# Moving the statistics of a running sum from VectorE to ScalarE in a convolution block

## The chip, the cores and the metric

The kernel runs on one core of a Trainium2 chip. The metric is the device time of one launch in microseconds (us). Before the change it is 3136.35 us, the median of three runs from 3134.98 to 3144.19 us.

## The reference

Two layers on x of 4 x 256 x 56 x 56, all in fp32. Layer 0 is a ResNeXt-like block in which every path has a batch norm of its own; layer 1 is full self-attention over the 3136 pixels of an image.

```python
y = einsum('bchw,kc->bkhw', x, w1) + b1;  y = relu(bn(y, g1, be1))        # 256 -> 128
y = grouped_conv3x3(y, w2, groups=32) + b2;  y = relu(bn(y, g2, be2))
y = y.reshape(B, 32, 4, H, W)
y = einsum('bphxy,pch->bpcxy', y, w3) + b3                                 # 32 paths, 4 -> 256 each
y = relu(bn_paths(y, g3, be3))
s = sum(y, axis=1) + x
x = bn(s, g4, be4)                    # mean and variance of s per channel, over batch and pixels
q, k, v = Wq x, Wk x, Wv x
out = gamma * (v softmax(q^T k)^T) + x
```

The change concerns the mean and the variance of `s` in the last batch norm of layer 0.

## The kernel before

Channels lie on partitions: 256 channels are two halves of 128. An image's 3136 pixels are seven pieces of 448 (`CHUNK`); with four images there are 28 chunks (`NALL`), numbered n = 4 j + b. The kernel has these stages: the first convolution, its batch norm, the grouped convolution, its batch norm, the setup of the path weights (scale and bias of `bn_paths` are folded into `path_w`), then the **paths stage** (about 350 to 1017 us), and the attention (about 1027 us to the end).

In the paths stage, for each chunk, each of the 32 paths is a product of two matmuls (a half each) of 98 rows x 448 columns into two PSUM banks, and ReLU of it is added to the chunk's running sum in SBUF, `sums[b]`, a buf of [128, 2, 448] fp32. Eight banks make a ring of four slots (`PAIRRING`). The order is written out by hand:

- PE goes through periods of 32 positions. Position p uses slot p mod 4 and must wait until the product of position p - 4 has been read. Positions 1, 4, 8, 11, 14, 17, 20, 24, 27 and 30 of period m (`BY_ACT`) belong to ACT and to chunk m. The other 22 belong to DVE: the first four (`SHIFT`) to DVE's row m - 2, the rest to row m - 1.
- ACT (`relu_chunk`, L717) takes ReLU of its ten products of a chunk, PSUM to one of four `act_out` buffers in SBUF. "Relu k" below is its k-th, from 0.
- POOL (`sum_chunk`, L607) adds these ten to the chunk's sum, beginning with x (`x_again`). Before it writes the buffer of chunk n it waits until chunk n - 4 has been stored (`s_stored`) and its statistics taken (`s_stats`).
- DVE (`row`, L958) adds relu of the other 22 products with one scalar_tensor_tensor each, straight from PSUM. Its row r holds the second half of chunk r - 1 and the first half of chunk r in turns; its first item on chunk r waits for POOL's last add on it. Chunk 0 is all DVE's.
- After item 5 of row r (`STATS_AFTER`), DVE takes the statistics of chunk r - 2 with two bn_stats, one per half (`chunk_stats`, L940).
- SP stores a complete sum to `s_spill` in DRAM, then loads the next products' inputs (`staged`, twelve DMAs) and x.

After the last row DVE takes chunk 27's statistics, then per half: bn_aggr over all 28 chunks (L833), var + eps (L834), ACT's root (L727), reciprocal, scale and bias (L837 to L840). `bn4_ready` then lets the attention's loads begin. `link(...)` makes DVE wait for its own instruction before it goes on.

Of the kernel before, what the change touches and what calls it, by code (L numbers as in the profile page):

```python
# [15 lines left out]
ALU = mybir.AluOpType  # L16
ACT = mybir.ActivationFunctionType
# [31 lines left out]
SUMS = 4  # L49
SHIFT = 4  # L50
STATS_AFTER = 5
FIRST_STEADY = 4

# [42 lines left out]
def sums_after(row, at):  # L97

    if isinstance(row, int) and row == 0:
        return N_DVE - ALONE + at + 1  # L100
    if isinstance(row, int) and row == NALL:
        return row * N_DVE + at // 2 + 1
    return row * N_DVE + at + 1
# [13 lines left out]
def conv_attention_kernel(nc, x, w1, b1, g1, be1, w2, b2, g2, be2, w3, b3, g3, be3, g4, be4,  # L117
# [9 lines left out]
    def place(name, shape, dtype=F32, at=None):  # L127

        size = 4
        for n in shape[1:]:  # L130
            size *= n
        offset = cursor[0] if at is None else at
        if at is None:
            cursor[0] += (size + 31) // 32 * 32
        return nc.alloc_sbuf_tensor_at(name, list(shape), dtype, offset=offset)
# [11 lines left out]
    def c1(name, n=1):  # L147
        if name not in col:
            col[name] = (sum(w for _, w in col.values()), n)
            assert sum(w for _, w in col.values()) <= 64  # L150
        at, w = col[name]
        return vec[:, at:at + w]
# [50 lines left out]
            for i in range(SUMS + ACTRING)]  # L203
    assert bufs_at + (len(bufs) + 4) * wide <= l0_end
    sums, act_out = bufs[:SUMS], bufs[SUMS:]
    x_again = [place(f"x_again{i}", [PART, HALVES, CHUNK], at=spare[i]) for i in range(2)]

# [34 lines left out]
    def sem(name):  # L243
        return nc.alloc_semaphore(name)
# [109 lines left out]
    pool_added = sem("pool_added")  # L354
    s_stats = sem("s_stats")
    s_stored = [sem(f"s_stored{i}") for i in range(SUMS)]
    bn4_ready = sem("bn4_ready")

    xp_loaded = [sem(f"xp_loaded{i}") for i in range(2)]
# [34 lines left out]

    def chunk_of(b, j):
        return y_raw[:, b, bass.ds(j * CHUNK, CHUNK)]

    def padded(t, b, row, rows, left):
        return t[:, b, bass.ds(row, rows), left:left + IMG]
# [10 lines left out]
    with nc.Block() as block:  # L410
# [152 lines left out]
        def _(pool):  # L563
# [34 lines left out]
            def sum_chunk(j, b):  # L598
                n = j * BATCH + b
                pool.wait_ge(s_stored[b], 16 + 16 * j)  # L600
                pool.wait_ge(s_stats, 2 * n + 2)
                pool.wait_ge(x_again_in[b % 2], (j * 2 + b // 2 + 1) * 16)
                for k in range(N_ACT):
                    pool.wait_ge(act_read, n * N_ACT + k + 1)
                    if k:
                        pool.wait_ge(pool_added, ACTRING + n * N_ACT + k)
                    pool.tensor_tensor(sums[b][:, :, :],  # L607
                                       act_out[(b * N_ACT + k) % ACTRING][:, :, :],
                                       (sums[b] if k else x_again[b % 2])[:, :, :],
                                       ALU.add).then_inc(pool_added, 1)  # L610
# [37 lines left out]
        def _(act):  # L648
            A = act.activation

            def root(k):

                act.wait_ge(var_ready, k + 1)

            for free, n in ((y1_stored, BATCH), (y2_stored, BATCH), (y2_turned, BATCH),
                            (act_read, N_ACT), (s_evac, ONE), (o_evac, ONE)):
                act.sem_inc(free, n)
            act.wait_ge(w1_loaded, 2 * 16)
            with act.Fori(0, NCH) as j:  # L660
# [47 lines left out]
                  scale=groups[rows, p * HDIM:p * HDIM + 1]).then_inc(path_w_low, 1)  # L708

            def relu_chunk(j, b):
                n = j * BATCH + b
                for k, p in enumerate(BY_ACT):
                    act.wait_ge(z_act_done, n * N_ACT + k + 1)
                    act.wait_ge(pool_added, n * N_ACT + k + 1)
                    s = 2 * (p % PAIRRING)
                    A(act_out[(b * N_ACT + k) % ACTRING][:, :, :], ps[:, s:s + 2, 0:CHUNK],  # L717
                      ACT.Relu).then_inc(act_read, 1)

            for b in range(1, BATCH):  # L720
                relu_chunk(0, b)
            with act.Fori(1, NCH) as j:
                for b in range(BATCH):
                    relu_chunk(j, b)
            for k in range(HALVES):
                root(3 + k)
                A(c1(f"sd4_{k}"), c1(f"var4_{k}"), ACT.Sqrt).then_inc(sd_ready, 1)  # L727

            act.wait_ge(bn4_ready, 1)  # L730
# [59 lines left out]
        def _(dve):  # L790
# [10 lines left out]

            for free, n in ((y1_split, BATCH), (y2_t_ready, BATCH), (dve_read, N_DVE - ALONE),
                            (s_stats, 2 * BATCH), (proj_lo, USLACK), (sub_done, ONE),
                            (lo_done, ONE)):
                dve.sem_inc(free, n)

# [125 lines left out]
            dve.sem_inc(path_w_ready, 1)  # L933

            def chunk_stats(c, slot):

                dve.wait_ge(dve_read, sums_after(c + 1, N_DVE - 1))
                for k in range(HALVES):
                    dve.bn_stats(stats_at(k, c), sums[slot][:, k]).then_inc(s_stats, 1)  # L940

            def row(r, like):

                for d, c, i in row_items(like):
                    pos = [q for q in range(PATHS) if q not in BY_ACT][(d + SHIFT) % N_DVE]
                    s, acc = 2 * (pos % PAIRRING), sums[c % SUMS][:, :, :]
                    dve.wait_ge(z_dve_done, sums_after(r, d))  # L947
                    if i == 0 and like:
                        dve.wait_ge(pool_added, ACTRING + (r + 1) * N_ACT)
                    elif i == 0:  # L950
                        dve.wait_ge(x_again_in[0], 16)
                    elif like == 0:
                        dve.wait_ge(dve_read, sums_after(0, d - 1))
                    elif d == 1:
                        dve.wait_ge(dve_read, sums_after(r - 1, N_DVE - 2 if like > 1 else ALONE - 1))
                    else:
                        dve.wait_ge(dve_read, sums_after(r, d - 2))
                    dve.scalar_tensor_tensor(acc, ps[:, s:s + 2, 0:CHUNK], 0.0,  # L958
                                             acc if i or like else x_again[0][:, :, :],
                                             ALU.max, ALU.add).then_inc(dve_read, 1)  # L960
                    if d == STATS_AFTER and like >= 2:
                        chunk_stats(r - 2, (like - 2) % SUMS)

            row(0, 0)
            row(1, 1)
            with dve.Fori(0, NCH - 1) as j:
                for b in range(BATCH):
                    row(j * BATCH + b + 2, b + 2)
            for r in range(NALL - 2, NALL + 1):
                row(r, r)  # L970
            chunk_stats(NALL - 1, (NALL - 1) % SUMS)
            dve.wait_ge(s_stats, 2 * BATCH + NALL * HALVES)
            for k in range(HALVES):
                bn_coefs(k, stats[:, k].rearrange("p n s -> p (n s)"), c1("g4", 2)[:, k:k + 1],
                         c1("be4", 2)[:, k:k + 1], c1("scale4", 2)[:, k:k + 1],
                         c1("bias4", 2)[:, k:k + 1], c1(f"var4_{k}"), c1(f"sd4_{k}"), 3 + k,
                         mean_var[:, k])
            dve.sem_inc(bn4_ready, 1)

# [394 lines left out]
```

## Time and profile before

| | |
|---|---|
| median of the runs | 3136.35 us |
| the profiled execution | 3138.0 us |
| its span, first to last instruction | 3136.2 us |
| mean granted TensorE clock | 0.927 of full |
| busy PE, DVE, ACT, POOL | 90%, 76%, 52%, 47% |
| paths stage | about 350 to 1017 us |
| from the last sum to `bn4_ready` | 1017.13 to about 1022.7 us |

A timeline merges equal instructions that follow each other closely into one row with their count. Buffer numbers are left out, so `buf<-buf,buf` is an add in SBUF on `sums` and `act_out`.

### The profile page before, as it was taken

What the parts mean: (1) busy time and instruction counts of PE and PEld (TensorE: products, weight loads), DVE (VectorE), ACT (ScalarE), POOL (GpSimd) and SP (SyncE); (2) the same over time, 40 slices, a digit from 0 to 9 for tenths busy, and PEclk for the clock granted to TensorE, in tenths of its full rate; (3) what the DMA queues carried; (4) which work ended last, traced back from release to release, by engine and by line L of the source; (5) the groups of instructions that cost most, each with busy time, mean ns of one, the idle gap of its engine ahead of it and who ended that gap; (6) DMA issues with size and microseconds to landing.
All of it is one profiled execution on the core that took longest, in us unless ns stands there. A gap on an engine that the chain in (4) does not pass through costs nothing.

```text
span 3136.2 us, 48804 instructions
## 1 busy us (share of the span) xinstructions
PE 2820.2 (90%) x12817; PEld 2371.9 (76%) x12817; DVE 2388.0 (76%) x3537; ACT 1619.3 (52%) x2848; POOL 1475.5 (47%) x1000
## 2 busy tenths in 40 slices
PE   7996488888887799999799999979999988999997
PEld 3885355555654689999589999868999977898995
DVE  4318799999999577777757777775777786677787
ACT  4214233333341456666546666654666655566664
POOL 3000599999994034454404454431444451244455
PEclk8998688888886899999899999989999999999999
DMA  6000222222220200001100010020000001000010
GB/s 183 0 0 0 73 62 74 70 66 76 63 73 31 72 1 18 18 18 34 58 21 1 18 35 18 18 78 1 14 22 18 18 30 66 1 18 18 18 35 18
DMA packets 78323, 114.08 MB, mean 36 GB/s; under 512 B 18466, under 2 KB 75106, under 8 KB 78178
## 3 DMA queue, kind: packets, MB, share of 16 engines
q1 hardware_dynamic: 78210, 112.72, 11.9%
q8 instruction: 53, 0.87, 0.1%
q14 instruction: 60, 0.49, 0.1%
HBM read 66.61 MB, written 25.69 MB: 29 GB/s over the span
## 4 chain that ended last, share of the span: by engine, by line
PE 71%; DVE 12%; issue 12%; ACT 2%; DMA 1%; SPq 1%; POOL 1%; DVEq 1%; ACTq 0%; POOLq 0%
PE ps L1114 70%; DVE buf L958 6%; DVE p_lo L1039 2%; DVE stats L940 1%; DMA x_ring<-in_x 1%; ACT xp_f L738 1%; POOL p_sum L634 1%; PE ps L1306 0%; SPq L419 0%; ACT p_hi L773 0%; DVEq L947 0%; DVE xp_hi L800 0%; ACT y_raw L690 0%; DVE p_f L1086 0%; DVE path_w L251 0%
## 5 line engine op out<-in xcount | busy, mean ns | idle before, releaser
L634 POOL TENSOR_TENSOR p_sum<-p_f,p_sum 128x448 f32<-128x448 f32 (+1 forms) x644 | 769.0, 1194 | 662.6 <-DVE p_lo L1039 658.2
L1114 PE MATMUL ps<-staged,path_w 98*128 98x448 f32 x1792 | 572.7, 465 | 125.9 <-DVE buf L958 85.9
L958 DVE SCALAR_TENSOR_TENSOR buf<-ps,buf 128x896 f32<-128x896 f32 x625 | 630.6, 1084 | 4.4 <-PE ps L1114 0.9
L1114 PEld LDWEIGHTS ps<-staged,path_w 98*128 98x128 f32 x1792 | 386.3, 237 | 312.1 <-DVE buf L958 244.2
L1032 DVE TENSOR_TENSOR row_max<-ps,row_max 128x448 f32<-128x448 f32 (+1 forms) x644 | 399.2, 620 | 249.8 <-ACT scores L761 249.8
L1114 PE MATMUL ps<-p_hi,v_hi 128*128 128x448 f32 (+1 forms) x1400 | 533.1, 381 | 49.6 <-DVE p_lo L1039 49.4
L773 ACT ACTIVATE p_hi<-p_f 128x448 fp32r<-128x448 f32 (+1 forms) x700 | 404.2, 577 | 333.8 <-PE ps L1114 327.7
L1039 DVE TENSOR_TENSOR p_lo<-p_f,p_hi 128x448 fp32r<-128x448 f32 (+1 forms) x700 | 540.3, 773 | 3.3 <-ACT p_hi L773 1.2
L607 POOL TENSOR_TENSOR buf<-buf,buf 128x896 f32<-128x896 f32 x243 | 512.5, 2109 | 54.2 <-ACT buf L717 36.7
L1114 PE MATMUL ps<-xq_hi,t_hi 128*128 (+1 forms) x1400 | 530.3, 379 | 5.1 <-DVE v_lo L1005 5.1
L1114 PE MATMUL ps<-p_lo,v_hi 128*128 128x448 f32 (+1 forms) x1400 | 517.9, 370 | 0.0
L1114 PE MATMUL ps<-p_hi,v_lo 128*128 128x448 f32 (+1 forms) x1400 | 517.5, 370 | 0.0
L1114 PE MATMUL ps<-xq_lo,t_hi 128*128 (+1 forms) x1400 | 513.8, 367 | 0.0
L1114 PE MATMUL ps<-xq_hi,t_lo 128*128 (+1 forms) x1400 | 513.6, 367 | 0.0
L767 ACT ACTIVATE p_f<-p_f 128x448 f32<-128x448 f32 (+1 forms) x700 | 397.9, 568 | 182.9 <-DVE p_f L1086 172.7
L1086 DVE TENSOR_TENSOR p_f<-scores,ps 128x448 f32<-128x448 f32 (+1 forms) x700 | 424.1, 613 | 69.9 <-POOL p_sum L634 60.8
L717 ACT ACTIVATE buf<-ps 128x896 f32<-128x896 f32 x270 | 247.9, 918 | 400.7 <-PE ps L1114 378.4
L761 ACT ACTIVATE scores<-ps 128x448 f32<-128x448 f32 (+1 forms) x700 | 376.8, 538 | 120.5 <-PE ps L1114 84.9
L1114 PEld LDWEIGHTS ps<-p_hi,v_hi 128*128 128x128 f32 (+1 forms) x1400 | 266.7, 190 | 108.1 <-DVE p_lo L1039 66.5
L634 POOL TENSOR_TENSOR p_sum<-p_f 128x448 f32<-128x448 f32 x28 | 32.3, 1154 | 605.6 <-DVE p_lo L1039 605.6
L1114 PEld LDWEIGHTS ps<-xq_hi,t_hi 128*128 128x128 f32 (+1 forms) x1400 | 261.4, 187 | 37.3 <-issue 11.3
L1114 PEld LDWEIGHTS ps<-xq_lo,t_hi 128*128 128x128 f32 (+1 forms) x1400 | 261.3, 187 | 32.6 <-issue 8.6
(146 smaller groups left out, 3038.1 us busy)
## 6 DMA issues: line engine op xcount, KB each, us to landing
xq_f<-s_spill SPq DMA_DIRECT2D x30, 448.0 KB, 4.5
x_ring<-in_x SPq DMA_DIRECT2D x28, 448.0 KB, 4.3
staged<-y_hi SPq DMA_DIRECT2D x224, 56.0 KB, 1.9
x_again<-in_x SPq DMA_DIRECT2D x28, 448.0 KB, 3.4
s_spill<-buf SPq DMA_DIRECT2D x28, 448.0 KB, 3.2
x_res<-s_spill SPq DMA_DIRECT2D x28, 448.0 KB, 4.1
out<-o_buf SPq DMA_DIRECT2D x28, 448.0 KB, 2.7
xp_f<-s_spill SPq DMA_DIRECT2D x12, 896.0 KB, 5.0
```

Source lines behind the costliest of these rows:

```text
L607: pool.tensor_tensor(sums[b][:, :, :], act_out[(b * N_ACT + k) % ACTRING][:, :, :], (sums[b] if k else x_again[b % 2])[:, :, :], ALU.add). ...
L634: pool.tensor_tensor(p_sum[0:m, :], p_f[0:m, i % FRING], (p_f[0:m, 0] if i == 1 else p_sum[0:m, :]), ALU.add)\
L717: A(act_out[(b * N_ACT + k) % ACTRING][:, :, :], ps[:, s:s + 2, 0:CHUNK], ACT.Relu).then_inc(act_read, 1)
L738: A(xp_f[q % 2][:, k, 0:w], xp_f[q % 2][:, k, 0:w], ACT.Identity, bias=c1("bias4", 2)[:, k:k + 1], scale=c1("scale4", 2)[:, k:k + 1])\
L761: A(scores[0:m, i], ps[0:m, i % SRING, 0:CHUNK], ACT.Copy).then_inc(s_evac, 1)
L767: A(p_f[0:m, i % FRING], p_f[0:m, i % FRING], ACT.Exp).then_inc(exp_done, 1)
L773: A(p_hi[0:m, i % PRING], p_f[0:m, i % FRING], ACT.Copy).then_inc(hi_done, 1)
L958: dve.scalar_tensor_tensor(acc, ps[:, s:s + 2, 0:CHUNK], 0.0, acc if i or like else x_again[0][:, :, :], ALU.max, ALU.add).then_inc(dve_re ...
L1032: dve.tensor_tensor(row_max[0:m, :], ps[0:m, i % SRING, 0:CHUNK], scores[0:m, 0] if i == 1 else row_max[0:m, :], ALU.max)\
L1039: dve.tensor_tensor(p_lo[0:m, i % PRING], p_f[0:m, i % FRING], p_hi[0:m, i % PRING].bitcast(F32), ALU.subtract)\
L1086: dve.tensor_tensor(p_f[0:m, i % FRING], scores[0:m, i], ps[0:m, BANK_MAX, 0:CHUNK], ALU.subtract)\
L1114: return nc.tensor.matmul(out, lhsT, rhs, start=start, stop=stop)
```

## The change

DVE no longer takes the statistics of each chunk. ACT takes, of each half of each chunk, the sum of (s + shift) and of (s + shift) squared, by an Identity and a Square ACTIVATE with `accum_out`, whose elementwise output goes to a tile that nobody reads (`dull`). The shift is minus the mean of chunk 0, which DVE takes once, in row 2 (`shift_by_first`). The four moments of chunk n - 3 stand in ACT's order behind relus 3, 4, 5 and 6 of chunk n; those of the last three chunks stand behind the last relu. POOL's wait on `s_stats` counts four per chunk instead of two. At the end DVE adds up the 28 partial sums of both halves at once and forms variance, scale and bias for both halves in one chain, with a single root.

```diff
+MOMENTS_AFTER = (3, 4, 5, 6)
+    dull = place("dull", [PART, CHUNK], at=l0_base + PATHS * CIN * 4 + 2 * BLOCKS * CHUNK * 4)
...
-                pool.wait_ge(s_stats, 2 * n + 2)
+                pool.wait_ge(s_stats, 2 * HALVES * (n + 1))
...
+            def moment(c, slot, step):
+                k, q = divmod(step, 2)
+                if step == 0:
+                    act.wait_ge(shift_ready, 1)
+                    act.wait_ge(dve_read, sums_after(c + 1, N_DVE - 1))
+                act.wait_ge(s_stats, 2 * HALVES * (SUMS + c) + step)
+                A(dull[:, :], sums[slot][:, k], ACT.Square if q else ACT.Identity,
+                  bias=c1("shift4", 2)[:, k:k + 1], accum_out=stats_of(k, c)[:, q:q + 1])\
+                    .then_inc(s_stats, 1)
...
                       ACT.Relu).then_inc(act_read, 1)
+                    if k in MOMENTS_AFTER and (not isinstance(n, int) or n >= 3):
+                        moment(n - 3, (b - 3) % SUMS, MOMENTS_AFTER.index(k))
...
-            for k in range(HALVES):
-                root(3 + k)
-                A(c1(f"sd4_{k}"), c1(f"var4_{k}"), ACT.Sqrt).then_inc(sd_ready, 1)
+            for c in range(NALL - 3, NALL):
+                for step in range(2 * HALVES):
+                    moment(c, c % SUMS, step)
+            root(3)
+            A(c1("sd4", 2), c1("var4", 2), ACT.Sqrt).then_inc(sd_ready, 1)
...
-            def chunk_stats(c, slot):
-
-                dve.wait_ge(dve_read, sums_after(c + 1, N_DVE - 1))
+            def shift_by_first():
+
+                dve.wait_ge(dve_read, sums_after(1, N_DVE - 1))
                 for k in range(HALVES):
-                    dve.bn_stats(stats_at(k, c), sums[slot][:, k]).then_inc(s_stats, 1)
+                    link(dve.bn_stats(stats_at(k, 0), sums[0][:, k]))
+                    link(dve.bn_aggr(mean_var[:, k], stats_at(k, 0)))
+                link(dve.tensor_scalar(c1("shift4", 2), mean_var[:, :, 0], -1.0, None, ALU.mult))
+                dve.sem_inc(shift_ready, 1)
...
-                    if d == STATS_AFTER and like >= 2:
-                        chunk_stats(r - 2, (like - 2) % SUMS)
+                    if d == STATS_AFTER and like == 2:
+                        shift_by_first()
...
-            chunk_stats(NALL - 1, (NALL - 1) % SUMS)
-            dve.wait_ge(s_stats, 2 * BATCH + NALL * HALVES)
-            for k in range(HALVES):
-                bn_coefs(k, stats[:, k].rearrange("p n s -> p (n s)"), c1("g4", 2)[:, k:k + 1],
...
+            dve.wait_ge(s_stats, 2 * HALVES * (SUMS + NALL))
+            link(dve.tensor_reduce(c1("first4", 2), stats[:, :, :, 0], AX.X, ALU.add))
+            link(dve.tensor_reduce(c1("second4", 2), stats[:, :, :, 1], AX.X, ALU.add))
+            link(dve.tensor_scalar(c1("first4", 2), c1("first4", 2), 1.0 / TOTAL, None, ALU.mult))
+            link(dve.tensor_tensor(c1("square4", 2), c1("first4", 2), c1("first4", 2), ALU.mult))
+            link(dve.scalar_tensor_tensor(c1("var4", 2), c1("second4", 2), 1.0 / TOTAL,
+                                          c1("square4", 2), ALU.mult, ALU.subtract))
+            link(dve.tensor_scalar(c1("var4", 2), c1("var4", 2), EPS, None, ALU.add))
+            dve.sem_inc(var_ready, 1)
+            link(dve.tensor_tensor(c1("first4", 2), c1("first4", 2), c1("shift4", 2),
+                                   ALU.subtract))
+            dve.wait_ge(sd_ready, 4)
+            link(dve.reciprocal(c1("sd4", 2), c1("sd4", 2)))
+            link(dve.tensor_tensor(c1("scale4", 2), c1("g4", 2), c1("sd4", 2), ALU.mult))
+            link(dve.tensor_tensor(c1("square4", 2), c1("first4", 2), c1("scale4", 2), ALU.mult))
+            link(dve.tensor_tensor(c1("bias4", 2), c1("be4", 2), c1("square4", 2), ALU.subtract))
             dve.sem_inc(bn4_ready, 1)
```

## Rows read from the trace of the kernel before

**Rows 1.** The page: busy time by engine, and the granted clock in 40 slices.
```profile
PE 2820.2 (90%) x12817; PEld 2371.9 (76%) x12817; DVE 2388.0 (76%) x3537; ACT 1619.3 (52%) x2848; POOL 1475.5 (47%) x1000
...
PEclk8998688888886899999899999989999999999999
```

**Rows 2.** Windows, all engines: busy us (instructions), clock, DMA share, GB/s.
```profile
409.00:986.00 577.00, 498.84 (x1593) 338.24 (x1592) 576.62 (x601) 225.03 (x245) 518.50 (x247) 0.83 0.24 67
```

**Rows 3.** Timeline of DVE: start us, busy us, what, count.
```profile
408.89 1.14 DVE L940 BATCH_NORM_STATS2 stats<-buf 128x448 f32 x2
...
478.43 1.14 DVE L940 BATCH_NORM_STATS2 stats<-buf 128x448 f32 x2
...
639.98 1.14 DVE L940 BATCH_NORM_STATS2 stats<-buf 128x448 f32 x2
641.04 22.08 DVE L958 SCALAR_TENSOR_TENSOR buf<-ps,buf 128x896 f32<-128x896 f32 x22
663.04 1.14 DVE L940 BATCH_NORM_STATS2 stats<-buf 128x448 f32 x2
...
985.89 1.14 DVE L940 BATCH_NORM_STATS2 stats<-buf 128x6 f32<-128x448 f32 x2
```

**Rows 4.** Timeline of POOL, same columns, with the idle time before in brackets.
```profile
382.69 17.87 POOL L607 TENSOR_TENSOR buf<-buf,buf 128x896 f32<-128x896 f32 x8 [1.04 <-ACT buf L717]
...
446.99 2.12 POOL L607 TENSOR_TENSOR buf<-buf,x_again 128x896 f32<-128x896 f32 x1
449.18 10.84 POOL L607 TENSOR_TENSOR buf<-buf,buf 128x896 f32<-128x896 f32 x5
...
463.54 6.55 POOL L607 TENSOR_TENSOR buf<-buf,buf 128x896 f32<-128x896 f32 x3 [0.87 <-ACT buf L717]
470.04 2.12 POOL L607 TENSOR_TENSOR buf<-buf,x_again 128x896 f32<-128x896 f32 x1
```

**Rows 5.** Waits, 350 to 1025 us: us in total, times, longest.
```profile
POOL buf L607 <- ACT buf L717: 63.7, 55, 26.6
```

**Rows 6.** Windows, L1114 alone: PE busy, PE weight loads busy, clock, DMA.
```profile
667.00:673.00 6.00, 6.00 (x17) 4.87 (x17) 0.50 0.27 76
...
543.80:557.40 13.60, 13.60 (x36) 11.45 (x37) 0.50 0.37 101
```

**Rows 7.** Single lines of ACT: ns min/median/max, first and last start.
```profile
L697 ACT ACTIVATE y_c<-y_raw,vec x28: 652/668/669, 261.8 to 302.4; 128x448 f32 x28
...
L727 ACT ACTIVATE vec<-vec x2: 202/202/203, 1019.5 to 1021.7; 128x1 f32<-128x1 f32 x2
```

**Rows 8.** Timeline of ACT: relus 4, 5 and 6 of a chunk.
```profile
661.90 0.92 ACT L717 ACTIVATE buf<-ps 128x896 f32<-128x896 f32 x1 [1.08 <-PE ps L1114]
663.89 0.92 ACT L717 ACTIVATE buf<-ps 128x896 f32<-128x896 f32 x1 [1.08 <-PE ps L1114]
667.02 0.92 ACT L717 ACTIVATE buf<-ps 128x896 f32<-128x896 f32 x1 [2.21 <-PE ps L1114]
```

**Rows 9.** Timeline of DVE at the end of the stage.
```profile
1017.13 1.15 DVE L940 BATCH_NORM_STATS2 stats<-buf 128x6 f32<-128x448 f32 x2
1018.31 0.91 DVE L833 BATCH_NORM_AGGREGATE mean_var<-stats 128x2 f32<-128x168 f32 x1
...
1019.74 0.16 DVE L837 RECIPROCAL vec<-vec 128x1 f32<-128x1 f32 x1 [0.33 <-ACT vec L727]
1019.94 0.16 DVE L838 TENSOR_TENSOR vec<-vec 128x1 f32<-128x1 f32 x1
...
1022.53 0.16 DVE L840 TENSOR_TENSOR vec<-vec 128x1 f32<-128x1 f32 x1
```

**Rows 10.** Groups by line, ACT's table loads: count | busy us, mean ns.
```profile
L663 ACT ACT_TABLE_LOAD x7 | 9.0, 1283 | 23.1 <-PE ps L1114 23.1
...
L738 ACT ACT_TABLE_LOAD x4 | 5.1, 1283 | 7.8 <-issue 6.7 <-DVEq L978 1.0
...
L666 ACT ACT_TABLE_LOAD x1 | 1.3, 1283 | 0.0
```

More of the change, by code:

```diff
@@ L356, in conv_attention_kernel @@
     s_stored = [sem(f"s_stored{i}") for i in range(SUMS)]
+    shift_ready = sem("shift_ready")
     bn4_ready = sem("bn4_ready")
@@ L396, in chunk_of, with stats_of @@
         return y_raw[:, b, bass.ds(j * CHUNK, CHUNK)]
+    def stats_of(k, n):
+        return stats[:, k, bass.ds(n, 1)].rearrange("p o s -> p (o s)")
     def padded(t, b, row, rows, left):
@@ L656, in _ @@
             for free, n in ((y1_stored, BATCH), (y2_stored, BATCH), (y2_turned, BATCH),
-                            (act_read, N_ACT), (s_evac, ONE), (o_evac, ONE)):
+                            (act_read, N_ACT), (s_stats, 2 * HALVES * SUMS), (s_evac, ONE), (o_evac, ONE)):
                 act.sem_inc(free, n)
@@ L803, in _ @@
             for free, n in ((y1_split, BATCH), (y2_t_ready, BATCH), (dve_read, N_DVE - ALONE),
-                            (s_stats, 2 * BATCH), (proj_lo, USLACK), (sub_done, ONE),
+                            (proj_lo, USLACK), (sub_done, ONE),
                             (lo_done, ONE)):
@@ L960, in row @@
                                              ALU.max, ALU.add).then_inc(dve_read, 1)
-                    if d == STATS_AFTER and like >= 2:
-                        chunk_stats(r - 2, (like - 2) % SUMS)
-            row(0, 0)
-            row(1, 1)
+                    if d == STATS_AFTER and like == 2:
+                        shift_by_first()
+            for r in range(3):
+                row(r, r)
             with dve.Fori(0, NCH - 1) as j:
                 for b in range(BATCH):
-                    row(j * BATCH + b + 2, b + 2)
@@ L969, in _ @@
-            for r in range(NALL - 2, NALL + 1):
+                    row(j * BATCH + b + 3, b + 3)
+            for r in range(NALL - 1, NALL + 1):
                 row(r, r)
-            chunk_stats(NALL - 1, (NALL - 1) % SUMS)
-            dve.wait_ge(s_stats, 2 * BATCH + NALL * HALVES)
-            for k in range(HALVES):
-                bn_coefs(k, stats[:, k].rearrange("p n s -> p (n s)"), c1("g4", 2)[:, k:k + 1],
-                         c1("be4", 2)[:, k:k + 1], c1("scale4", 2)[:, k:k + 1],
-                         c1("bias4", 2)[:, k:k + 1], c1(f"var4_{k}"), c1(f"sd4_{k}"), 3 + k,
-                         mean_var[:, k])
+            dve.wait_ge(s_stats, 2 * HALVES * (SUMS + NALL))
```

## The prediction

> **What bounds the kernel now.** I looked first at the engines' shares and the granted clock over the span. PE has the largest share of all engines, but in the paths stage, which is the stretch that the change touches, the clock line swings between full speed and half [rows 1]. So I read that stage alone. Between 409 and 986 us DVE is busy 576.62 of 577 us, POOL 518.50, PE 498.84 and ACT 225.03 [rows 2]. DVE is the bound there, and the work in question is DVE's own. DVE's order of time shows it without a gap: a row (22 sums of one product pair each) takes 22.00 us from 641.04 to its end, or 1.00 us a sum, and the two bn_stats take 1.05 us more, from 639.98 to 641.04 (the displayed 1.14 us overlaps the next start). From one pair of bn_stats to the next are 23.05 us [rows 3]. There are 25 such rows from 408.89 to 985.89, 577.0 us, a mean of 23.08: 0.03 us a row, 0.75 us in all, are lost to something else. That the stage is DVE's is also why a busy DVE here is worth its full time, where the same instruction in the attention stage, which is PE's, would not be.
>
> **Who comes next.** POOL. With its input ready it starts an add every 2.19 us (449.18 less 446.99), and one chunk follows the other after 470.04 - 446.99 = 23.05 us with waits inside, one of them 0.87 us, that are put down to ACT [rows 4]. Over the stage POOL waited 63.7 us for ACT [rows 5]. Nine gaps of 2.19 and a last one of some 2.07 (the add on x_again starts under the end of the add before) give POOL a floor of 21.8 us a chunk. That is only 0.2 us under DVE's 22.00. In the first chunks, in code outside the loop, POOL starts every 2.25 us: 8 adds take 17.87 us [rows 4], and (17.87 - 2.11) / 7 = 2.25.
>
> PE has a floor of its own only at half clock: there it is busy all 6.00 of 6 us, and all 13.60 of 13.6 us with 36 to 37 matmuls, one started every 0.373 us or so [rows 6]. The 64 matmuls of a period (32 positions, two each) then take 23.9 us, against DVE's new 22.00.
>
> **The bn_stats that go.** Of 28 pairs, one (chunk 0) is replaced, one stands behind the last sum and 26 stand between sums: 26 x 1.05 = 27.3 us off DVE, which is the bound [rows 3]. That is the whole gain.
>
> **The moments on ACT.** Each chunk gets four ACTIVATEs of 128x448 with a bias from SBUF and a sum output. The nearest row is the centring of y2, same shape, same kind of bias, SBUF to SBUF: 0.668 us. Reading the sum out may be an instruction of its own: the one-column ACTIVATE takes 0.202 [rows 7]. No row shows a sum output. I take 0.87 us; the bounds are 0.6 (nothing for the sum, some overlap) and 1.3 (twice the small instruction, and sequencer work). The moments go behind relus 3 to 6 of a chunk. Relus 4, 5 and 6 start 1.99 and 3.13 us apart, with 1.08 us idle before relus 4 and 5 [rows 8]; the 3.13 has the bn_stats' 1.05 in it, so 2.07 remain, and 1.08 idle there too. A moment of 0.87 fits into 1.07 with little to spare. Four relus and four moments must fit between the start of relu 3 and that of relu 7. Between relus lie 2, 2, 2 and 3 of DVE's sums, so that is 9 us: (9 - 4 x 0.92) / 4 = 1.3 us a moment. Even the upper bound is nearly hidden. If that cover goes, the relu is late, the PSUM slot that it reads comes free late, and PE, then DVE, wait.
>
> The waits that a moment adds are over when it comes. It wants chunk c = n - 3 complete. Position 11 of a period, the product that relu 3 reads, needs the slot of position 7, which is item 1 of DVE's row n - 1, and DVE is in order, so row n - 2 has ended. POOL's new wait, for the moments of chunk n - 4, is met in ACT's order ahead of relu 0 of chunk n. SP's queue gets nothing new.
>
> **Row 2: the shift, once.** DVE now runs, each waiting for the one before, bn_stats, bn_aggr on 6 values, twice, and a small tensor_scalar. With 0.66 for bn_stats, 0.2 for the small ones (their pitch is 0.20, and the bn_aggr over 168 values takes 0.91 [rows 9], an upper bound for 6) that is 2 x 0.86 + 0.2 = 1.9 us, between 1.7 and 3.3, against 1.05 before. Here ACT's wait for shift_ready is a real one: it waits behind relu 3 (position 11), while DVE is ready with the shift only after the sum of position 13. Queued behind it is relu 4, and its slot is needed for position 18. After the shift DVE has positions 15 and 16 ready, 2.0 us; the moment, relu 4 and two matmuls take 0.87 + 0.92 + 0.7 = 2.5. So DVE loses 0.5 to 0.6 more. Row 2 costs 1.9 - 1.05 + 0.6 = 1.45 us; bounds 0.6 and 4. POOL gets relu 4 late by that time and some 2 to 3 us of its work slips. It is ahead by about as much: it ends a chunk at 470.04 [rows 4], and the DVE row that needs this chunk begins six sums before 478.43 [rows 3], 2.4 us later. I charge nothing for it.
>
> **The half-clock stretches.** In one microsecond at half clock PE makes 1/0.746 positions and DVE wants 32/22 of them: DVE gains 0.08 us on it. The mean clock of 0.83 [rows 2] means that a share of 0.34, 196 us, is at half clock, so 196 x 0.078 = 15 us would be lost if nothing were stored up ahead. The ring of four slots stores about 1 us, refilled in each full-clock stretch; the stretches are mostly 6.8 us long and cost 0.5 each. So far 0.75 us came through in all. The bn_stats gave PE some of that time back (0.34 x 27 = 9 us), so I put the new loss at 2.0 us, 1.25 more than now; bounds 0 and 9. The pauses of PE behind each bn_stats disappear, which speaks for a clock no lower than now. The Trainium skill (TensorE: Matmul & The Clock Gate, Part 1) says that the default is throttled and that activity releases the throttle; by it, the denser PE would lose nothing at all and this term would be 0.
>
> **The end.** Now 1017.13 to 1022.69, 5.56 us, go into the last bn_stats and two chains of bn_aggr and small steps [rows 9]. Then: four moments, each waiting for the one before, 4 x (0.87 + 0.09) = 3.85 us; two reductions over 56 values and four small steps, six x 0.2 = 1.2; the root and its handover, 0.33; four steps, 0.8; and 0.1 for the handover: 6.3 us. It costs 0.75 us; bounds -0.8 (moments at 0.6) and +1.8 (at 1.2).
>
> **Sum.** -27.3 + 1.25 + 1.45 + 0.75 = -23.85 us. The profiled execution took 3138.0 us (span 3136.2), which would become 3114.1. It lies 1.65 us above the median of the runs, 3136.35, and by that I predict 3112.5.
>
> **Rivals.**
> (a) POOL becomes the bound. It needs adds at 2.25 us instead of 2.19. For it: the first chunks show that pitch, and the margin is 0.2 us a row. Against it: that pitch is seen only outside the loop. A chunk then takes 9 x 2.25 + 2.07 = 22.3 us, the gain is 26 x 0.75 = 19.5, less 2.2 for row 2 and the end: 17.3 us, 3119. Chance 0.13.
> (b) PE at half clock becomes the bound in more than a third of the rows, or the store ahead is smaller than I think. At the bound of 9 us: 27.3 - 9 - 2.2 = 16 us, 3120; with the half-clock share up to 0.5 and nothing stored, 0.5 x 1.87 x 26 = 24 us lost: 3135. Chance 0.10, half of it within 0.3% of now.
> (c) Slower: the tables of ACT. If Square is not in the set that holds Relu and Identity, there are four loads in a chunk, at 1.28 us each (9.0 us for 7 [rows 10]). Then four relus, four moments and four loads take 3.7 + 3.5 + 5.1 = 12.3 us where 9 are there: 3.3 late, less 1 us stored, 2.3 us a row against 1.05 gained, and another load ahead of the root. 26 x 1.25 + 3.5 = +36 us, 3172. It decides from a moment of 1.3 + (1.05 + 1) / 4 = 1.8 us on. For it: nothing in the trace runs Square. Against it: Copy, Relu, Identity and Sqrt share a set, as the trace has twelve loads in all, at the lines of the first pass, of its root and of the attention [rows 10], and none between. The Trainium skill (ScalarE: Activation LUTs, Table sets: the hidden batching unit) says that the cheap functions are in every set as filler; by that no load is added. Chance 0.07.
> (d) The change doesn't do what it says: DVE's sums run at PE's or ACT's pace as soon as the bn_stats are gone, with a gain under 9 us, around 3131. Against it: 22 sums in a row start 1.00 us apart without a gap. Chance 0.05.
> The forecast has 0.65.
>
> **Range and chances.** From 3109 (no loss at half clock, a short end) to 3122, which takes in (a) and the mild end of (b). A measurement can tell about 0.3%, 9.4 us, from no change. Faster 0.65 + 0.13 + 0.05 = 0.83, the same 0.10, slower 0.07.
>
> **What the new profile would show.** Right: DVE still at 100% with 22 sums in 22.0 to 22.2 us and no bn_stats after row 2; POOL's share up to some 96%; ACT's idle time before relus 4 to 6 down to 0.2 us or so; a moment of 0.65 to 0.9 us; no table load in the stage. Wrong: DVE waiting for PE in each row (then see whether PE waits for ACT's relu or is at half clock), or for POOL at a row's start; a table load under Square; an end of much over 6.3 us.

## The result and the profile after

The changed kernel takes 3123.57 us (median of six runs, 3115.48 to 3128.39) against 3138.82 for the kernel before (six runs). The ratio is 0.9948, 95% interval 0.9931 to 0.9965: faster by 15 us, where 24 were forecast. The median lies 1.6 us above the forecast's range of 3109 to 3122. The profiled execution took 3122.27 us, its span is 3120.6.

The page after, busy time and clock (answers [rows 1]):

```profile
PE 2809.1 (90%) x12817; PEld 2358.3 (76%) x12817; DVE 2362.4 (76%) x3485; ACT 1693.4 (54%) x3071; POOL 1477.3 (47%) x1000
...
PEclk8998688888886999999899999989999999999998
```

The same window of the two kernels, all engines, 420 to 980 us: first the changed kernel, then the kernel before. The columns are those of [rows 2].

```profile
420.00:980.00 560.00, 487.60 (x1587) 327.37 (x1588) 554.55 (x552) 287.03 (x442) 513.41 (x244) 0.85 0.24 68
```
```profile
420.00:980.00 560.00, 483.29 (x1552) 327.08 (x1550) 559.62 (x584) 221.35 (x241) 508.88 (x242) 0.83 0.24 67
```

DVE is no longer fully busy: 5.4 us of gaps have appeared where there were 0.4. ACT has taken 66 us more. Before, 48 of the 584 DVE instructions are bn_stats, so 536 sums fit into 560 us; now 552 do. A row of 22 sums is 22 x 560 / 552 = 22.3 us; by the starts of the sums in the trace it is 22.37 us over rows 3 to 26, against 23.07 before. 22.00 was the forecast base.

DVE's timeline after, from row 2 on (answers [rows 3]):

```profile
409.90 0.61 DVE L961 BATCH_NORM_STATS2 stats<-buf 128x6 f32<-128x448 f32 x1
410.55 0.18 DVE L962 BATCH_NORM_AGGREGATE mean_var<-stats 128x2 f32<-128x6 f32 x1
410.76 0.63 DVE L961 BATCH_NORM_STATS2 stats<-buf 128x6 f32<-128x448 f32 x1
411.43 0.18 DVE L962 BATCH_NORM_AGGREGATE mean_var<-stats 128x2 f32<-128x6 f32 x1
411.64 0.17 DVE L963 TENSOR_SCALAR vec<-mean_var 128x2 f32<-128x2 f32 x1
412.03 2.09 DVE L982 SCALAR_TENSOR_TENSOR buf<-ps,buf 128x896 f32<-128x896 f32 x2 [0.22 <-DVE vec L963]
414.67 2.09 DVE L982 SCALAR_TENSOR_TENSOR buf<-ps,buf 128x896 f32<-128x896 f32 x2 [0.55 <-PE ps L1147]
...
673.77 18.07 DVE L982 SCALAR_TENSOR_TENSOR buf<-ps,buf 128x896 f32<-128x896 f32 x18
691.98 2.09 DVE L982 SCALAR_TENSOR_TENSOR buf<-ps,buf 128x896 f32<-128x896 f32 x2 [0.15 <-PE ps L1147]
694.22 42.09 DVE L982 SCALAR_TENSOR_TENSOR buf<-ps,buf 128x896 f32<-128x896 f32 x42 [0.15 <-PE ps L1147]
...
987.89 13.05 DVE L982 SCALAR_TENSOR_TENSOR buf<-ps,buf 128x896 f32<-128x896 f32 x11 [0.21 <-PE ps L1147]
1004.19 0.25 DVE L996 TENSOR_REDUCE vec<-stats 128x2 f32<-128x56 f32 x1 [3.25 <-ACT dull L724]
...
1006.52 0.16 DVE L1010 TENSOR_TENSOR vec<-vec 128x2 f32<-128x2 f32 x1
```

There is no bn_stats after row 2. In their place stand pairs of small gaps, 0.15 us of displayed idle each, put down to PE. A sum that comes behind such a gap starts 1.23 us after the one before instead of 1.00 (a sum is shown as 1.08 us long, so that the displayed idle is 0.08 less than what is lost). PE's timeline and its windows around the pair at 691.98 and 694.22 (the windows show L1147 alone, columns as [rows 6]):

```profile
684.89 1.67 PE L1147 MATMUL ps<-staged,path_w 98*128 98x448 f32 x6 [0.33 <-DVE buf L982]
686.89 0.68 PE L1147 MATMUL ps<-staged,path_w 98*128 98x448 f32 x2 [0.32 <-DVE buf L982]
687.88 8.26 PE L1147 MATMUL ps<-staged,path_w 98*128 98x448 f32 x24 [0.32 <-DVE buf L982]
696.37 1.67 PE L1147 MATMUL ps<-staged,path_w 98*128 98x448 f32 x6 [0.22 <-DVE buf L982]
...
688.00:694.80 6.80, 6.80 (x19) 6.01 (x20) 0.50 0.00 0
```

Until 687 PE waits for DVE after every product or two. From 688.0 to 694.8 the granted clock is 0.50 and PE doesn't wait at all: its 24 matmuls from 687.88 on are one piece, and now DVE waits for it. Of the 9.2 us by which sums start late in rows 3 to 26, 8.9 lie in such stretches (1.5 before the change). Between 430 and 970 us there are 18 stretches of 6.8 us, with two of these late sums each, and eight of 3.4 us, with none.

### The profile page after: what moved, and what is told of

Read it like the earlier page. It is cut to its first block, busy times and chain, and to the rows that moved or that the text cites. A ratio compares the mean times of both kernels' runs of the same rounds, so it can differ in the third digit from the quotient of the medians.

```text
span 3120.6 us, 49142 instructions
## 1 busy us (share of the span) xinstructions
PE 2809.1 (90%) x12817; PEld 2358.3 (76%) x12817; DVE 2362.4 (76%) x3485; ACT 1693.4 (54%) x3071; POOL 1477.3 (47%) x1000
## 4 chain that ended last, share of the span: by engine, by line
PE 70%; issue 13%; DVE 12%; ACT 2%; SPq 1%; DMA 1%; DVEq 1%; POOL 1%; ACTq 0%; POOLq 0%
PE ps L1147 69%; DVE buf L982 5%; DVE p_lo L1072 2%; POOL p_sum L640 1%; ACT xp_f L759 1%; DVE xq_f L1019 0%; DMA x_ring<-in_x 0%; SPq L425 0%; DVEq L971 0%; PE ps L1339 0%; DVE xp_hi L821 0%; DVE p_f L1119 0%; ACT y_raw L696 0%; ACT p_hi L794 0%; DVE path_w L253 0%
## 5 line engine op out<-in xcount | busy, mean ns | idle before, releaser
L1147 PE MATMUL ps<-staged,path_w 98*128 98x448 f32 x1792 | 561.0, 455 | 120.8 <-DVE buf L982 79.3
L1147 PEld LDWEIGHTS ps<-staged,path_w 98*128 98x128 f32 x1792 | 376.8, 231 | 304.9 <-DVE buf L982 233.9
L1147 PE MATMUL ps<-p_hi,v_hi 128*128 128x448 f32 (+1 forms) x1400 | 532.8, 381 | 48.2 <-DVE p_lo L1072 47.6
L1147 PE MATMUL ps<-xq_hi,t_hi 128*128 (+1 forms) x1400 | 529.8, 378 | 5.1 <-DVE v_lo L1038 5.1
L1147 PE MATMUL ps<-p_hi,v_lo 128*128 128x448 f32 (+1 forms) x1400 | 517.2, 369 | 0.0
L1147 PE MATMUL ps<-p_lo,v_hi 128*128 128x448 f32 (+1 forms) x1400 | 517.2, 369 | 0.0
L1147 PE MATMUL ps<-xq_lo,t_hi 128*128 (+1 forms) x1400 | 513.6, 367 | 0.0
L1147 PE MATMUL ps<-xq_hi,t_lo 128*128 (+1 forms) x1400 | 513.3, 367 | 0.0
L1147 PEld LDWEIGHTS ps<-p_hi,v_hi 128*128 128x128 f32 (+1 forms) x1400 | 266.6, 190 | 110.3 <-DVE p_lo L1072 69.3
L1147 PEld LDWEIGHTS ps<-xq_hi,t_hi 128*128 128x128 f32 (+1 forms) x1400 | 261.4, 187 | 37.4 <-issue 12.0
L1147 PEld LDWEIGHTS ps<-xq_lo,t_hi 128*128 128x128 f32 (+1 forms) x1400 | 261.2, 187 | 32.6 <-issue 8.7
```

The costliest lines, as they stand in the source:

```text
L1147: return nc.tensor.matmul(out, lhsT, rhs, start=start, stop=stop)
```

## The experiments

In what follows, "late" is the time by which sums start more than 1.00 us after the one before, over rows 3 to 26. Times of rows are from the starts of the sums in each profile; the changed kernel has 22.37 us with 8.9 us late at half clock.

**Are ACT's relus late because of the moments?** Each moment over 8 columns only.

```diff
-                A(dull[:, :], sums[slot][:, k], ACT.Square if q else ACT.Identity,
+                A(dull[:, 0:8], sums[slot][:, k, 0:8], ACT.Square if q else ACT.Identity,
```

> The changed kernel with each moment over 8 columns of a half instead of 448, so the statistics of the sum are wrong; all waits and counts stay. Theory C (the half clock of PE): a row of DVE stays at about 22.36 us (the changed kernel's mean over rows 3 to 26) with the sums started late at half clock only, as ACT's relus are never late. Theory A (a relu queued behind a moment frees its slot late): rows come down towards 22.0 us, some 8 us less in the stage. The end is about 1.7 us shorter by either, since the four last moments are short.

Measured: 3122.61 us, ratio to the kernel before 0.9961 (0.9947 to 0.9975). Its moments take 0.291 us instead of 0.659. All engines, 420 to 980 us, and two lines of DVE's timeline:

```profile
420.00:980.00 560.00, 488.00 (x1587) 328.60 (x1586) 554.22 (x552) 250.44 (x442) 512.86 (x243) 0.85 0.24 68
...
579.78 2.09 DVE L982 SCALAR_TENSOR_TENSOR buf<-ps,buf 128x896 f32<-128x896 f32 x2 [0.15 <-PE ps L1147]
582.02 11.11 DVE L982 SCALAR_TENSOR_TENSOR buf<-ps,buf 128x896 f32<-128x896 f32 x11 [0.15 <-PE ps L1147]
```

ACT is 37 us less busy, and DVE does the same 552 sums with the same pairs of gaps: rows of 22.39 us, 9.4 us late at half clock. Theory A falls: the length of the moments has no part in the loss of these rows. It does count in row 2 (24.61 us against 24.99) and at the end (1.5 us shorter; 1.7 was expected).

**Is it PE's pace at half clock?** Fewer columns for PE alone, in the changed kernel and in the kernel before.

```diff
+                    w = CHUNK if like < FIRST_STEADY else 384
                     for k in range(HALVES):
-                        ins = mm(ps[:, s + k, 0:CHUNK], path_w[:, p, k * PART:(k + 1) * PART],
-                                 staged[c % SUMS][p // BPATHS][:, :])
+                        ins = mm(ps[:, s + k, 0:w], path_w[:, p, k * PART:(k + 1) * PART],
+                                 staged[c % SUMS][p // BPATHS][:, 0:w])
```

> The changed kernel with the matmuls of the paths stage over 384 of 448 columns (all of them from the fifth period on), so the sums of the last 64 columns are of stale products. Theory C: at half clock a product pair takes 0.64 us instead of 0.746, under the 0.667 us that two sums in three positions leave it, so no sum starts late and all rows take 22.0 us: 8 to 9 us less than the changed kernel. Theory A: the moments are as long as before, rows stay near 22.36. Theory P (POOL's floor of 21.8 us and its waits): rows stay near 22.36 as POOL's adds are untouched.

> The kernel before with the same cut to 384 columns in the paths stage, same part of the output wrong. Theory C: its rows are 23.07 us with 0.02 to 0.07 lost at half clock, so they come to 23.05 and the time falls by 1 us at most; the difference between this kernel and the changed one with 384 columns is then the whole 1.05 us a row, 25 us or so, against the 16 that were measured at 448 columns. Theory A or P: that difference stays at 16 us.

Measured: 3116.11 us for the changed kernel with 384 columns, ratio 0.9937 (0.9920 to 0.9954); 3136.5 us for the kernel before with 384, ratio 1.0001 (0.9992 to 1.0011). The window of the first, and its DVE timeline:

```profile
420.00:980.00 560.00, 553.08 (x1609) 466.46 (x1608) 559.79 (x562) 289.31 (x448) 512.29 (x244) 0.51 0.24 68
...
419.39 561.30 DVE L982 SCALAR_TENSOR_TENSOR buf<-ps,buf 128x896 f32<-128x896 f32 x562
```

562 sums in 561.30 us without a gap, a row of 21.95 us, although the clock is 0.51, so at half nearly all the time. PE is what the sums waited for, and what made them wait is its pace of 0.746 us a position at half clock, against 0.640 here. POOL does its adds unchanged (512 us), so its floor isn't what holds the rows at 22.37. The kernel before, with 384 columns, is at half clock too and has rows of 23.01 us, as its window and its DVE timeline show:

```profile
420.00:980.00 560.00, 548.80 (x1555) 450.22 (x1554) 560.00 (x585) 221.10 (x241) 508.61 (x242) 0.51 0.24 67
...
617.66 22.02 DVE L958 SCALAR_TENSOR_TENSOR buf<-ps,buf 128x896 f32<-128x896 f32 x22
639.61 1.14 DVE L940 BATCH_NORM_STATS2 stats<-buf 128x448 f32 x2
640.67 22.02 DVE L958 SCALAR_TENSOR_TENSOR buf<-ps,buf 128x896 f32<-128x896 f32 x22
```

The difference between the two is 1.05 us a row, the whole of the bn_stats, where at 448 columns it is 0.71. In the spans of the profiled executions (3136.0 and 3110.4) that is 25.6 us; in the medians it is 20.4.

**How long may a moment be?** Each moment's ACTIVATE twice, then three times.

```diff
-                act.wait_ge(s_stats, 2 * HALVES * (SUMS + c) + step)
-                A(dull[:, :], sums[slot][:, k], ACT.Square if q else ACT.Identity,
-                  bias=c1("shift4", 2)[:, k:k + 1], accum_out=stats_of(k, c)[:, q:q + 1])\
-                    .then_inc(s_stats, 1)
+                for i in range(REPEAT):
+                    act.wait_ge(s_stats, REPEAT * (2 * HALVES * (SUMS + c) + step) + i)
+                    A(dull[:, :], sums[slot][:, k], ACT.Square if q else ACT.Identity,
+                      bias=c1("shift4", 2)[:, k:k + 1],
+                      accum_out=stats_of(k, c)[:, 2 * i + q:2 * i + q + 1]).then_inc(s_stats, 1)
```

> The changed kernel with each moment's ACTIVATE issued twice (the second one's sum goes to an unused column), so a moment takes 2 x 0.79 = 1.58 us of ACT instead of 0.79 (0.79 is the start-to-start time of the moments behind one another at the end of the stage). By the prediction's count of the cover (1.3 us a moment between relu 3 and relu 7, and about 1 us stored in the ring) four relus and four moments take 10.0 us where 9 are there: 0 to 0.3 us more a row than 22.36. If the ring stores nothing (as the sums that start late at each half-clock stretch suggest), 1.0 us more a row, some 25 us in all. The end is 3.2 us longer.

> The same with each moment three times, 2.37 us: 13.2 us of ACT where 9 are there. By the count with 1 us stored a row takes 22.0 + 3.2 = 25.2 us, and the kernel some 75 us more than the changed one: the cover ends between 1.3 and 2.4 us a moment. With nothing stored: 26.2 us a row. If ACT has no part in the time (its 46% of idle time counts as one pool): no change in the rows. The end is 6.4 us longer.

Measured: twice, 3126.42 us, ratio 0.9971 (0.9961 to 0.9981), rows of 22.34 us. Thrice, 3206.39 us, ratio 1.0229 (1.0211 to 1.0248), rows of 25.29 us. Waits of the one with three, 420 to 980 us:

```profile
PEld ps L1149 <- ACT buf L736: 92.9, 89, 2.1
...
DVE buf L984 <- PE ps L1149: 63.0, 101, 1.4
PE ps L1149 <- ACT buf L736: 51.7, 62, 1.7
```

At 1.6 us a moment nothing is lost in rows 3 to 26, and the count by which the ring stores nothing is out. In the profile the end takes 8.9 us instead of 5.7, the 3.2 that were expected, and row 2 takes 25.78 us instead of 24.99. At 2.4 us the chain of waits that was forecast for a missing cover is there: ACT's relu late, PE waits for its slot, DVE for PE. 25.2 us was the count with 1 us stored in the ring, 25.29 was measured. In this run the clock's mean also fell, to 0.73, which the count had left out, so the closeness of the two is in part luck. ACT is then busy 387 of 560 us, so it has 30% of its time free and is the bound all the same: the cover is counted between two relus, not over the stage.

**Does the pause give PE time?** The two bn_stats back on DVE, into an unused tile.

```diff
+                    if d == STATS_AFTER and like > 2:
+                        for k in range(HALVES):
+                            dve.bn_stats(pause[:, k], sums[(like - 2) % SUMS][:, k]).then_inc(paused, 1)
```

> The changed kernel with the two bn_stats put back on DVE after item 5 of each row, into an unused tile; ACT's moments stay. Theory C: the rows come back to 23.0 to 23.1 us, with under 0.1 us a row lost at half clock, although ACT does all its new work: DVE's pause is where PE caught up, and the pause costs only some 0.7 of its 1.05 us. Theory A: the late relus come on top of the pause, rows of 23.4 us.

Measured: 3144.14 us, ratio 1.0031 (1.0019 to 1.0043), rows of 23.41 us in the mean. That is theory A's number, and yet not for its reason, as DVE's timeline shows:

```profile
599.27 16.09 DVE L984 SCALAR_TENSOR_TENSOR buf<-ps,buf 128x896 f32<-128x896 f32 x16
616.79 6.08 DVE L984 SCALAR_TENSOR_TENSOR buf<-ps,buf 128x896 f32<-128x896 f32 x6 [1.43 <-PE ps L1152]
622.79 1.14 DVE L991 BATCH_NORM_STATS2 pause<-buf 128x6 f32<-128x448 f32 x2
623.85 22.07 DVE L984 SCALAR_TENSOR_TENSOR buf<-ps,buf 128x896 f32<-128x896 f32 x22
645.84 1.14 DVE L991 BATCH_NORM_STATS2 pause<-buf 128x6 f32<-128x448 f32 x2
```

The rows between are 23.05 us (622.79 to 645.84). A gap of 1.3 to 1.5 us stands behind the last sum of rows 6, 10, 14, 18 and 22, every fourth, where DVE's loop turns; PE, to which the view puts it down, had finished the next sum's product by 614.1 us, 2.7 us before that sum began at 616.79, and POOL's last add on its chunk had ended by 613.0. Without these five the mean is 23.1. At half clock only 1.3 us are late in all, as in the kernel before, and against 8.9 without the pause: that part of theory C is confirmed. What the gap at the loop's turn is was not pursued; the loop's body has eight bn_stats more than that of the changed kernel. Their number alone doesn't explain it, as the loop of the kernel before has the same eight and no such gap.

**The shift.** A memset instead of the chain.

```diff
-                for k in range(HALVES):
-                    link(dve.bn_stats(stats_at(k, 0), sums[0][:, k]))
-                    link(dve.bn_aggr(mean_var[:, k], stats_at(k, 0)))
-                link(dve.tensor_scalar(c1("shift4", 2), mean_var[:, :, 0], -1.0, None, ALU.mult))
+                link(dve.memset(c1("shift4", 2), 0.0))
```

> The changed kernel with the shift set to zero by one memset in row 2 instead of the two bn_stats and bn_aggr; the moments are then plain sums and sums of squares. Row 2 took 24.99 us against 22.99 for the row before it. Without the chain of five instructions (1.9 us) and with ACT's wait for it shortened, row 2 comes to 22.4 us or so and the kernel is 2 to 2.6 us faster than the changed one; rows 3 to 26 stay at 22.36. If the time of row 2 is covered elsewhere: no difference.

Measured: 3119.39 us, ratio 0.9953 (0.9939 to 0.9967), an interval that overlaps the changed kernel's. In the profile row 2 takes 23.17 us instead of 24.99, so the chain cost 1.8 us. The expected 22.4 us were not reached, as the wait of 0.55 us for PE is there without the chain:

```profile
409.05 0.06 DVE L960 MEMSET vec<- 128x2 f32 x1
409.35 2.09 DVE L979 SCALAR_TENSOR_TENSOR buf<-ps,buf 128x896 f32<-128x896 f32 x2 [0.23 <-DVE vec L960]
411.98 2.09 DVE L979 SCALAR_TENSOR_TENSOR buf<-ps,buf 128x896 f32<-128x896 f32 x2 [0.55 <-PE ps L1144]
```

**Can the clock be kept up?** Matmuls that compute nothing of use: the product of the first half once more, over 224 columns at every position, or over 448 at two or four positions of a period.

```diff
+                    if pos in (6, 13, 22, 29):
+                        mm(ps[:, s, 0:CHUNK], path_w[:, p, 0:PART],
+                           staged[c % SUMS][p // BPATHS][:, :])
                     for k in range(HALVES):
```

> The changed kernel with one more matmul of 224 columns ahead of each product pair, into the same bank, overwritten by the product; the output is unchanged. It makes PE busier where it waits for slots. If the granted clock follows PE's activity here, the half-clock stretches get rarer (now 171 us of 565), sums start late less often, and the rows fall towards 22.0 us: up to 8 us less. If the clock does not change, a product pair at half clock takes 0.93 us instead of 0.746, the loss in these stretches is multiplied and the kernel is slower, by 171 x (0.93/0.746 - 1) or up to 40 us.

> The changed kernel with one more matmul of 448 columns ahead of the products at positions 6 and 22 of each period, into the same bank, overwritten by the product; the output is unchanged. These are the two places where three DVE products follow one another and PE has the most time to spare. At full clock the extra 0.19 us fits into the slack of some 0.8 to 1.2 us. Theory C1 (the granted clock falls where PE streams too few columns for a while): the half-clock stretches get rarer or go, rows come down towards 22.0 us, up to 8 us less. Theory C2 (the clock does not depend on it): at half clock a row needs 66 x 0.373 = 24.6 us instead of 23.9, the loss there grows from 9 to about 14 us, and the kernel is 4 to 5 us slower than the changed one.

> The same at positions 6, 13, 22 and 29. C1: if two are too few and four are enough, this one has rows of 22.0 us where the one with two has not. C2: a row at half clock needs 68 x 0.373 = 25.4 us, some 9 us more than the changed kernel. If the clock stays at half for the whole stage, as it did with a shorter extra matmul at every position, rows are 25.4 us and the kernel some 70 us slower.

> The changed kernel itself on the same chip as the two with extra matmuls, to compare with. Its rows 3 to 26 took 22.36 us in the first profile, with 8.9 us of late sums at half clock; by theory C its time varies with the number of half-clock stretches, 22.2 to 22.5 us a row, ratio to the kernel before 0.993 to 0.997.

Measured, each against the kernel before on its own chip (the last three shared one):

| | median us | ratio (interval) | rows 3 to 26, us | late at half clock, us |
|---|---|---|---|---|
| 224 columns at each position | 3341.53 | 1.0660 (1.0637 to 1.0683) | 30.64 | 206 |
| changed kernel again | 3122.51 | 0.9959 (0.9949 to 0.9970) | 22.34 | 8.5 |
| 448 columns at two positions | 3121.84 | 0.9958 (0.9940 to 0.9977) | 22.08 | 2.6 |
| 448 columns at four positions | 3118.62 | 0.9942 (0.9921 to 0.9962) | 22.01 | 0.1 |

The window of the changed kernel again, of the one with two and of the one with four:

```profile
420.00:980.00 560.00, 488.29 (x1589) 327.04 (x1588) 554.85 (x553) 286.82 (x442) 512.82 (x243) 0.85 0.24 68
```
```profile
420.00:980.00 560.00, 481.87 (x1649) 297.89 (x1650) 558.48 (x559) 287.28 (x442) 513.52 (x244) 0.93 0.24 68
```
```profile
420.00:980.00 560.00, 484.11 (x1706) 290.33 (x1705) 559.34 (x561) 288.16 (x443) 515.07 (x244) 0.97 0.24 68
```

And the window of the one with 224 columns at every position:

```profile
420.00:980.00 560.00, 559.13 (x1749) 507.98 (x1748) 418.96 (x406) 214.67 (x330) 382.82 (x183) 0.50 0.19 53
```

With two and four more matmuls a period the clock goes from 0.85 to 0.93 to 0.97, the sums in the window from 553 to 559 to 561, and the rows reach the 22.0 us of the forecast. That is the other half of the proof. The loss is that of PE's pace at half clock: it goes when PE's work is shortened and the clock stays at half, and it goes when the clock is kept at full speed, though PE's work grows. Theory C2, a clock that doesn't depend on the extra work, is out. The 224 columns at every position did the opposite: the clock stayed at half from the stage's start to its end, PE was busy 559 of 560 us, and DVE did 401 sums in the window (the other five of its 406 instructions are those of the shift). Up to 40 us more were expected from it and 218 came, as the estimate left the share of half clock where it was. More work for PE is therefore no rule for a higher clock, and what decides the clock here stays open. Scale and bias were ready at 999.78 us (two) and 999.55 (four) against 1005.65, yet the spans are 3115.7, 3120.3 and 3120.8: the attention stage behind them took 2115.9, 2120.7 and 2115.1 us. Over all twelve further profiles this part, which no edit here touches, took 2104 to 2121 us. This scatter is larger than the 6 us by which scale and bias come sooner, and the intervals of the last three ratios overlap: the gain of the extra matmuls is shown for the stage and not for the whole kernel.

**Both together.** Four extra matmuls and no shift.

> The changed kernel with four extra matmuls a period (positions 6, 13, 22, 29) and with the shift set to zero instead of taken from chunk 0. Theory C: rows 3 to 26 take 22.0 us (22.005 with the four extra alone) and row 2 comes down from 25.1 to about 23.2; the scale and bias are ready at 1006.7 - 24 x 0.36 - 1.8, some 996 us, 10 us before the changed kernel and 26 before the kernel before. The attention stage took 2104 to 2121 us behind that in the profiles so far, whatever was changed ahead of it, so the total should lie at 3108 to 3118 us, a ratio of 0.992.

Measured: 3113.34 us (five runs, 3110.52 to 3118.48), ratio 0.9918 (0.9904 to 0.9932). This is the lowest ratio of all versions. Its interval lies below the second one of the changed kernel (from 0.9949) and just touches the first (from 0.9931). In its profile the clock was 0.95 in the window and rows 3 to 26 took 22.09 us, so a few half-clock stretches came back. Scale and bias were ready at 1000.44 us, 4 us later than expected: 2 of them lie in these rows, 1.4 in a later first sum (356.94 us). The time of the whole kernel came out inside its expected range, though the stage missed its own.

## Why the prediction was wrong

**The bound and the gain.** Right as to what goes. 26 pairs of bn_stats left DVE's path, and with PE out of the way (384 columns) each is worth 1.05 us a row. ACT as a cover: right. A moment takes 0.659 us and 0.191 for reading the accumulator, an instruction of its own; behind one another they start every 0.79 us (0.96 was taken: 0.87 and a handover). The group of ACT's moments, for the kernel's whole span:

```profile
L724 ACT ACTIVATE dull<-buf,vec 128x448 f32<-128x448 f32 x112 | 73.9, 659 | 38.8 <-DVE buf L982 34.3 <-DVEq L964 4.2
...
L724 ACT ACTIVATION_READ_ACCUMULATOR dull<-buf,vec (+1 forms) x112 | 21.4, 191 | 0.0
```

No table load was added: there are still twelve, at the lines of the same three places as in [rows 10], and none under Square. The Trainium skill (ScalarE: Activation LUTs, Table sets: the hidden batching unit) has the cheap functions, with relu, copy, identity and abs as its examples, in every set as filler; in this trace Square behaves as one of them. Rival (c) is out.

**The half-clock stretches: the step that failed.** The prediction put the new loss at 2.0 us, 1.25 more than before. Measured are 8.9 us, 7.4 more than the 1.5 before, inside the bounds of 0 and 9 but at their far end. By the lengths of the rows it is 8.2 more: rows 3 to 26 became 0.71 us shorter each, where 1.05 had left them. It is rival (b) in its mild form, which had 3120 us. Two things in the working were too kind. First, "the ring stores about 1 us, and a stretch costs 0.5". At full clock a product is indeed finished 0.8 to 1.2 us ahead of its sum. But half clock takes from that store at once, as a pair then needs 0.95 us to its end instead of 0.68, and the median lead in the stretches is 0.3 us. Second, the mean of 22 sums in 32 positions hides the pattern. Three positions with one of ACT's among them hold two sums, 2.00 us for DVE and 3 x 0.746 = 2.24 for PE. Each such group then costs 0.24 us, which is the 1.23 that stands in the trace; only the groups of four (2.98 against 3.00) are free. A stretch of 6.8 us holds two or three groups of three, and costs 0.5 us, about what it takes from the ring by the forecast's own count. In the 18 stretches of this length next to nothing was absorbed; only the eight of 3.4 us passed without a late sum. The doubled moments cost the rows nothing, so the ring does hold slack against a late relu; it did not hold against these stretches.

That half clock had cost only 0.75 us by that count in the kernel before was read as a strong ring. It was DVE's pause: with it, 1.3 to 1.5 us are late; without it, 8.9. The estimate for that, 0.34 x 27 = 9 us, stood in the text as a bound and should have been the value.

The rule that activity releases the throttle (the Trainium skill, TensorE: Matmul & The Clock Gate, Part 1) was to make this term 0. The mean clock did rise a little, 0.83 to 0.85, but the loss grew. The run with extra matmuls at four positions agrees with the rule (0.97). The run with them at every position does not: PE was busy 559 of 560 us at a clock of 0.50. Here the measurement decides.

**Row 2.** 24.99 us against 23.24 before, 1.75 us more; 1.45 was forecast. The order of events is the forecast one: DVE's chain of 1.9 us, ACT's wait of 4.2 us behind relu 3, and then 0.55 us of DVE for PE. That DVE's wait lies behind the moment is shown by the moments' length: with short ones row 2 takes 24.61 us, with doubled ones 25.78. **The end.** From the last sum (1000.94) to the last of the small steps (1006.68) are 5.74 us against 5.56: 0.2 us more, 0.75 forecast, because a moment is shorter than taken. **Not in the sum:** the first sum starts 0.8 us later than before (355.50 against 354.72), which may be no more than the scatter between executions: 354.5 to 356.9 in the other profiles.

Together, with 27.1 for the pairs (the one in the last row saved 0.85 instead of 1.05): 27.1 - 8.2 - 1.75 - 0.2 - 0.8 = 16.15 us, against the 16.0 by which scale and bias are ready sooner (1022.69 to 1006.68). The attention stage took the same (2113.5 and 2113.9 us). With 8.2 in place of 1.25 the forecast would have been 3119.5. Of the 4 us that are left to the measured median, 2.5 are no error of the working: the forecast stood on 3136.35 us for the kernel before, the median of three runs, and six runs gave 3138.82.

One slip in the chances: rival (b) had 0.10, half of it within 0.3% of no change, but all of it was counted as "the same". What came was its other half, a gain clear of the noise.

**Rival (a)**, POOL as the bound, is out too: its adds kept their pitch of 2.19 us, it was busy up to 515 of 560 us, and DVE's rows still reached 22.0 us. The margin of 0.2 us a row was enough.

## What to carry to other kernels

An engine that is busy 100% can still be feeding its neighbour by its pauses: before you take a pause away, look at what the next engine does with it, and at the lower of its two clocks rather than at the mean. Count a buffer ring against the local pattern of work (two sums in three positions), not against the average over a period. And count the cover of work that is slipped between two instructions by the interval between them: four moments of 1.6 us cost these rows nothing where 2.4 us cost 3 us a row, with the engine idle 30% of the time.

## What was not expected of the hardware

- A few matmuls that compute nothing made the stage faster, though not measurably the kernel: four of 448 columns a period brought the mean clock from 0.85 to 0.97 and the rows from 22.34 to 22.01 us. A shorter one at every position held the clock at half for the whole stage, at 559 of 560 us busy, and so did 384 columns instead of 448, with 553 busy.
- Reading out ACT's accumulator is an instruction of its own, 0.191 us. An ACTIVATE over 8 columns with a bias takes 0.291 us, over 448 columns 0.659.
- A gap of 1.3 to 1.5 us at each turn of DVE's loop in one version only, the changed kernel with two bn_stats put back in each row. The kernel before has the same bn_stats and no such gap. Its cause is open.
